# Kernel start: loads in another order, weight folds as scheduled steps, new step orders on all engines

### Which function is being tuned?

```python
h = relu(layernorm(x)); x = x + L0(adj, h)   # GAT, 4 heads of 128, elu, then 1 head of 256
h = relu(layernorm(x)); x = x + L1(h, adj)   # 3 x (attention, layernorm, gelu FFN of 1024, layernorm)
h = relu(layernorm(x)); x = x + L2(h, adj)   # 1 attention
h = relu(layernorm(x)); x = x + L3(h, adj)   # dot-product attention, elu
# attention of L0: e = leaky_relu(asrc[s] + adst[d]); masked softmax over s; weighted sum of xl = h @ W
# asrc = (h @ W1).a_src, folded into h @ (W1 a_src); likewise adst and the second layer's W2
```

### Which lines change?

The loads are issued in another order: x of unit 0, W1 and the two rows of attention vectors of the heads (`head_loads`), the adjacency of unit 0, x and adjacency of units 1 and 2, then the other rows of the first block and W2 (`row_loads`), then `loads`. Each group has its own semaphore. The fold into W1 becomes step `fold1` of unit 0's first graph behind its first statistics, that into W2 `fold2` in its first head; the old step `fold` is now `fold3`. GpSimd's addition of two rows becomes step `sum`. The reduces write their unused products to `waste` instead of Z, and the rows for the second layer go to another place in G. The words of all five engines are new; unit 0 comes first in each. The renaming of `fold` in the tables and waits is left out below, and of each word only the first line is shown.

```diff
             do("turn", 0, t - 1)
     do("norm", "n0", TILES - 1)
     do("turn", 0, TILES - 1)
+    if first:
+        do("fold1")
     do("cols1")
     do("maskT", 0)
     do("maskT", 1)
     do("rows", 0)
     do("xbias")
+    if first:
+        do("sum")
     do("values1", 0)
     every = HEADS * TILES
     do("max", 0, 0)
...
         if i:
             do("place", *divmod(i - 1, TILES))
             do("gather", *divmod(i - 1, TILES))
+        if first and (h, t) == (0, 2):
+            do("fold2")
         if t == 1 and h + 1 < HEADS:
             do("rows", h + 1)
         if t == 1 and h:
...
     for t in tiles:
         do("values2", t)
     if first:
-        do("fold")
+        do("fold3")
     attention(HEADS, lambda t: do("stat", "n1", t))
     for t in tiles:
         do("norm", "n1", t)
...
 def unit_steps(u):
 
 
-    s = [("load", (), 0), ("fetch", (), 0)]
+    s = [("fetch", (), 0), ("load", (), 0)]
     for g in range(GRAPHS[u]):
         more = g + 1 < GRAPHS[u]
         for name, n in graph_steps(u == 0 and g == 0):
...
 MERGES = {
-    "SP": ("2211000000111122220000111122220000111122220000102101100222001212"),
-    "POOL": ("2222202110111000012002201022002202201010101022220011110111100000000002010110110011100000000221122100"
...
-    "ACT": ("2222222020120222222222001120021102222222222222220022220022020000011010222222011011010001111111200100"
...
-    "PE": ("qrstevwxqrstungxbkteqwvrxseqtvrsheatgrxefdoruxflajgdnpkmjgnpeabovxmjofshrafhtrvlfrarivebcqfmjtqvbtcx"
...
-    "DVE": ("2222200000111121222222222222222202222220002220000222222210001111100000012111122000000222222200022211"
...
+    "SP": ("0011220000121112220000112112220000101210100222000012111222002121"),
+    "POOL": ("0000011111222220012000000000000002222210002222222200000111100002200110021111110001111111100000222221"
...
+    "ACT": ("0000000010020000000000000112200011221102100002000011200001100022000000222200000002222200000001001221"
...
+    "PE": ("abcdefghabcdungabcdhganujtpnebadhwnmbklfugabvduwqvtebhaftebfamodbqxfblufbwadecvripducbdfahkmjlvqhfhs"
...
+    "DVE": ("0000001111120200220200000000000000100000011100020000022200000000222200000000001121100022022200000002"
...
+        s_w1 = sem("block_0_rows_weights_loaded")
...
         nc.disable_value_cache = True
         block = ctx.enter_context(nc.Block())
         flat_heads = "h f -> (h f)"
-        first_loads = [
+
+        head_loads = [
             (W1[:, :, :], w1.rearrange("(k p) n -> p k n", p=P)),
             (G[0][:, 0:D1], as1.rearrange(flat_heads).partition_broadcast(P)),
             (G[0][:, D1:2 * D1], ad1.rearrange(flat_heads).partition_broadcast(P)),
-            (G[0][:, 2 * D1:2 * D1 + D], as2.rearrange(flat_heads).partition_broadcast(P)),
-            (G[0][:, 2 * D1 + D:2 * D1 + 2 * D], ad2.rearrange(flat_heads).partition_broadcast(P)),
-            (W2[:, :, 0:D], w2.rearrange("(k p) n -> p k n", p=P)),
+        ]
+        row_loads = [
             (b1row[:, :], b1.partition_broadcast(P)),
             (b2row[:, :], b2.partition_broadcast(P)),
+            (W2[:, :, 0:D], w2.rearrange("(k p) n -> p k n", p=P)),
+            (G[0][:, R:R + D], as2.rearrange(flat_heads).partition_broadcast(P)),
+            (G[0][:, R + D:R + 2 * D], ad2.rearrange(flat_heads).partition_broadcast(P)),
             (hbrow[:, :, :], be1.partition_broadcast(P)),
             (G[UNITS - 1][:, 0:LAYERS * D].rearrange("p (l d) -> p l d", d=D), fb2.partition_broadcast(P)),
         ]
...
                     if g:
                         sp.wait_ge(*product("haT", u, (KC - 1,), g - 1))
                     sp.dma_start(edges(u), adj_v[g * UNITS + u]).then_inc(s_adj[u], 16)
+                    if g == 0 and u == UNITS - 1:
+                        for dst, src in row_loads:
+                            sp.dma_start(dst, src).then_inc(s_w1, 16)
+                        for dst, src in loads:
+                            sp.dma_start(dst, src).then_inc(s_w, 16)
                 elif name == "fetch":
                     if g:
                         sp.wait_ge(*by("DVE", "out", u, (T - 1,), g - 1))
                     sp.dma_start(X[u][:, :, :], x_v[g * UNITS + u]).then_inc(s_x[u], 16)
                     if g == 0 and u == 0:
-                        for dst, src in first_loads:
+                        for dst, src in head_loads:
                             sp.dma_start(dst, src).then_inc(s_w0, 16)
-                    if g == 0 and u == UNITS - 1:
-                        for dst, src in loads:
-                            sp.dma_start(dst, src).then_inc(s_w, 16)
                 elif name == "projections":
                     sp.wait_ge(*product("down", u, (LAYERS - 1, T - 1), g))
                     for i, src in enumerate((w3t, attn3)):
...
                 pool.affine_select(out=m[:, :], in_=m[:, :], compare_op=ALU.not_equal, fill=v, base=0,
                                    pattern=[[-1, P]], channel_multiplier=1).then_inc(s_const, 1)
             pool.wait_ge(s_const, 4)
-            pool.wait_ge(s_w0, 16 * len(first_loads))
-            pool.tensor_tensor(hbrow[:, :, :], hbrow[:, :, :],
-                               G[UNITS - 1][:, 0:LAYERS * D].rearrange("p (l d) -> p l d", d=D), ALU.add).then_inc(s_const, 1)
+
             for name, u, n, g in ORDERS["POOL"]:
                 if name == "mask":
                     pool.wait_ge(*by("DVE", "mask", u, (), g))
...
                                        ALU.mult).then_inc(s_pool, 1)
                 elif name == "xbias":
                     pool.wait_ge(*by("ACT", "norm", u, ("n0", T - 1), g))
+                    if g == 0:
+                        pool.wait_ge(s_w1, 16 * len(row_loads))
                     for t in range(T):
                         ins = pool.tensor_tensor(X[u][:, t, :], X[u][:, t, :], b2row[:, :], ALU.add)
                     ins.then_inc(s_pool, 1)
+                elif name == "sum":
+                    pool.wait_ge(s_w1, 16 * len(row_loads))
+                    fb2rows = G[UNITS - 1][:, 0:LAYERS * D].rearrange("p (l d) -> p l d", d=D)
+                    pool.tensor_tensor(hbrow[:, :, :], hbrow[:, :, :], fb2rows, ALU.add).then_inc(s_pool, 1)
...
                         pool.wait_ge(*product("turn", u, (l + 1, T - 1), g))
                     if (l, t, g) == (0, 0, 0):
                         pool.wait_ge(s_w, 16 * len(loads))
-                        pool.wait_ge(s_const, 5)
+                        pool.wait_ge(*by("POOL", "sum", 0, (), 0))
                     h = HX[u][:, t, 0:D]
                     pool.tensor_tensor(h, R1(u, t), g1row[:, l, :], ALU.mult).then_inc(s_pool, 1)
                     pool.wait_ge(*by("POOL", name, u, n, g, "mul"))
...
                     b = begin(by("ACT", "norm", u, (of, t), g))
                     transposes(b, [normed_place(u, of, t)[:, c * P:(c + 1) * P] for c in range(KC)])
                 elif name == "cols1":
-                    b = begin(by("ACT", "turn", u, (0, T - 1), g), (s_fold, KC * 2 * HEADS + T * 2))
+                    b = begin(by("ACT", "turn", u, (0, T - 1), g), by("DVE", "fold1", 0, (), 0))
                     for t in range(T):
                         for k in range(KC):
                             ins = pe.matmul(b[:, t * 2 * HEADS:(t + 1) * 2 * HEADS],
...
                     ins.then_inc(s_pe, 1)
                 elif name == "values1":
                     t = n[0]
-                    b = begin(by("ACT", "turn", u, (0, T - 1), g), (s_w0, 16 * len(first_loads)))
+                    b = begin(by("ACT", "turn", u, (0, T - 1), g), (s_w0, 16 * len(head_loads)))
                     product_of(b[:, 0:D1], [HT(u, 0, k)[:, t * P:(t + 1) * P] for k in range(KC)],
                                [W1[:, k, :] for k in range(KC)])
                 elif name == "rows":
...
                     transposes(b, [head_tile(u, t, n[0]) for t in range(T)])
                 elif name == "values2":
                     t = n[0]
-                    b = begin(by("ACT", "turn1", u, (T - 1,), g))
+                    b = begin(by("ACT", "turn1", u, (T - 1,), g), by("DVE", "fold2", 0, (), 0))
                     product_of(b[:, 0:D + 2], [H1T(u, k)[:, t * P:(t + 1) * P] for k in range(T)],
                                [W2[:, k, :] for k in range(T)])
...
 
         @block.vector
         def _(dve):
-            dve.wait_ge(s_w0, 16 * len(first_loads))
             folds = 0
-            junk = Z[0][:, 0, :].bitcast(BF16)
-            for k in range(KC):
-                for c in range(2 * HEADS):
-                    h = c % HEADS
-                    dve.tensor_tensor_reduce(junk[:, 0:HF], W1[:, k, h * HF:(h + 1) * HF],
-                                             G[0][:, (c // HEADS) * D1 + h * HF:(c // HEADS) * D1 + (h + 1) * HF],
-                                             1.0, 0.0, ALU.mult, ALU.add, wa1[:, k, c:c + 1]).then_inc(s_fold, 1)
-                    folds += 1
-                    dve.wait_ge(s_fold, folds)
```

(156 more changed lines are left out.)

91 lines of the change are left out of this document (32 added, 59 removed).

### What did one profiled run look like?

The page is one execution under the profiler, slowest core; times in us unless marked ns, Lnnn a source line. Parts: engine busy times, 40 slices in busy tenths (PEclk is TensorE's granted clock), DMA queues, the critical chain, the costliest instruction groups (busy, mean ns, idle before and its releaser), DMA issues.

```text
span 3510.6 us, 47945 instructions
## 1 busy us (share of the span) xinstructions
PE 3283.2 (94%) x15776; PEld 2439.9 (70%) x15776; DVE 1862.5 (53%) x6914; ACT 2411.1 (69%) x3995; POOL 1345.6 (38%) x3576
## 2 busy tenths in 40 slices
PE   1999999898999999999999999998999999999998
PEld 1786766767667677776767767677776767776665
DVE  2665444645545555654554546565544657654445
ACT  1957557778687696678768757778766567865654
POOL 2015453432425434424442543422445422345352
PEclk9999999999999999999999999999999999999999
DMA  5000000000000000000000000000000110000000
GB/s 186 1 1 1 1 7 25 7 31 1 25 1 7 24 7 13 19 20 6 7 25 1 7 31 13 19 25 1 1 1 7 36 38 13 1 1 7 7 7 18
DMA packets 42632, 56.56 MB, mean 16 GB/s; under 512 B 2576, under 2 KB 32144, under 8 KB 42384
## 3 DMA queue, kind: packets, MB, share of 16 engines
q1 hardware_dynamic: 42384, 53.51, 4.8%
HBM read 45.11 MB, written 8.39 MB: 15 GB/s over the span
## 4 chain that ended last, share of the span: by engine, by line
PE 64%; ACT 15%; POOL 9%; DVE 8%; issue 3%; SPq 1%; DMA 0%; DVEq 0%; ACTq 0%
PE ring L818 54%; PE ring L813 9%; ACT Z L763 3%; ACT Z L755 2%; ACT L763 2%; POOL norm_c L670 2%; ACT L780 2%; ACT Z L768 2%; DVE Z L1019 1%; POOL HX L708 1%; DVE stats L978 1%; POOL HX L706 1%; DVE Z L1000 1%; ACT V L780 1%; POOL norm_c L672 1%
## 5 line engine op out<-in xcount | busy, mean ns | idle before, releaser
L667 POOL TENSOR_TENSOR norm_c<-mv,c_eps 128x1 f32<-128x1 f32 x640 | 136.4, 213 | 1664.6 <-DVE mv L980 1015.8
L818 PE MATMUL ring<-HX,Z 128*128 128x257 f32 x3072 | 738.7, 385 | 20.1 <-ACT Z L768 17.0
L818 PE MATMUL ring<-Z,FW 128*128 128x512 f32 x1536 | 698.8, 596 | 3.2 <-ACT Z L734 2.8
L818 PEld LDWEIGHTS ring<-HX,Z 128*128 128x128 f32 x3072 | 564.6, 191 | 117.7 <-ACT Z L768 28.9
L763 ACT ACTIVATE Z<-Z,cols 128x512 f32<-128x512 f32 x640 | 456.6, 717 | 107.8 <-DVE cols L1033 51.4
L818 PEld LDWEIGHTS ring<-Z,FW 128*128 128x128 f32 x1536 | 281.3, 191 | 281.0 <-issue 270.0
L755 ACT ACTIVATE Z<-Z,ab 128x512 f32<-128x512 f32 x576 | 409.4, 716 | 67.5 <-DVE cols L1019 66.8
L813 PE MATMUL ring<-ident,Z 128*128 128x128 f32 x2560 | 387.5, 278 | 63.4 <-ACT Z L763 59.1
L1046 DVE RECIPROCAL rden<-ring 128x1 f32<-128x1 f32 x640 | 105.1, 164 | 624.5 <-PE ring L818 622.4
L813 PEld LDWEIGHTS ring<-ident,Z 128*128 128x128 f32 x2560 | 305.8, 143 | 184.5 <-ACT Z L763 114.6
L768 ACT ACTIVATE Z<-ring 128x512 f32<-128x512 f32 x640 | 370.4, 586 | 52.6 <-PE ring L813 51.9
(11 more groups left out here) (107 smaller groups left out, 5350.0 us busy)
## 6 DMA issues: line engine op xcount, KB each, us to landing
V<-in_adj SPq DMA_DIRECT2D x16, 1024.0 KB, 5.4
X<-in_x SPq DMA_DIRECT2D x16, 512.0 KB, 4.8
out<-G SPq DMA_DIRECT2D x16, 512.0 KB, 3.2
FW<-in_L_gnn_W SPq DMA_DIRECT2D x6, 1024.0 KB, 10.7
V<-in_L_gnn_W SPq DMA_DIRECT2D x16, 256.0 KB, 2.9
V<-in_L_gnn_attn SPq DMA_DIRECT2D x16, 256.0 KB, 3.2
W<-in_L_gnn_W SPq DMA_DIRECT2D x2, 512.0 KB, 10.5
s_row<-in_L_gnn_attn_w SPq DMA_DIRECT2D x6, 128.0 KB, 9.6
```

Source lines behind the costliest of these rows:

```text
L667: pool.tensor_tensor(c[:, 0, t:t + 1], mv[u][:, t, 1:2], c_eps[:, :], ALU.add).then_inc(s_pool, 1)
L818: ins = pe.matmul(b, left, right, start=(k == 0), stop=(k == len(lhs) - 1))
```

### How fast was the old version?

| what | value |
|---|---|
| median of three runs | 3514.24 us |
| the profiled execution's own time | 3512.35 us |
| its span | 3510.6 us |
| PE (matmul) busy | 3283.2 us, 94% |
| PE weight load busy | 2439.9 us, 70% |
| ScalarE busy | 2411.1 us, 69% |
| VectorE busy | 1862.5 us, 53% |
| GpSimd busy | 1345.6 us, 38% |
| chain that ended last, by engine | PE 64%, ScalarE 15%, GpSimd 9%, VectorE 8%, issue 3% |
| DMA share, first of 40 slices, then the rest | 50%, then 0 to 10% |

### Did it help?

Run time went down by 3.4%.

The changed kernel takes 3392.95 us (median of 4 runs, 3390.56 to 3398.66) against 3514.84 us before: ratio 0.9655, 95% interval 0.9639 to 0.9672, that is 122 us less. The forecast was 3460 us.

What follows compares the result with a forecast made beforehand. The prediction took TensorE to bound the kernel nearly everywhere except the exposed start. Some 55 us gained there, with new orders moving the sum some 15 us either way, gave 3460 us against 3514.84 us before, range 3440 to 3482.

Steps and rivals of the forecast that it cites:

- That TensorE bounds the kernel except at the start: Whole kernel: TensorE is the limit nearly everywhere, but idle at the start until 69.25 us.
- That the start is exposed and each microsecond of an earlier first graph comes off the end: Kernel start: steady work near 18 to 20 us instead of 76 us, a gain of some 55 us.
- may give back a few microseconds: Behind the early start: the pipeline fills with one unit at first, since the other units' data land by some 21 us.
- That the new orders move the time by some 15 us either way: Middle of the kernel: new orders act on remaining waits, the largest 57.1 us behind ScalarE's exponentials; some 15 us either way.
- The way to a loss: Steps placed where inputs come late: waits more than double, eating the 55 us; about 3525 us, chance of slower 0.02.

### Why was the prediction right in direction and wrong in size?

The main cause of the 122 us is the new step orders, not the new start. With the new loads and folds but the step orders of before, the kernel took 3468.9 us: the start gains 45 us (3514 to 3469), and the orders 76 us (3469 to 3393). With the new orders and VectorE held until all weights had landed, so that its first products with the folded weights began 45.4 us later, it took 3437.9 us, 45 us more than the changed kernel. That kernel keeps some 10 us of the earlier start (its products begin at 66.15 us, against 76.42 us before), so behind a late start the orders are worth 66 to 76 us; they are the larger part either way.

**That TensorE bounds the kernel except at the start: right.** It is busy 94% of the span before and 96% after. But the chain that ended last ran through it for only 64% of the span before, and 67% after: when the kernel ended hung on the other engines' work too.

**That the start is exposed and each microsecond of an earlier first graph comes off the end: right, and mis-sized.** The forecast had a gain of 55 us and steady work from 18 to 20 us on. The products with the folded weights began at 20.80 us instead of 76.42 us, 55.6 us earlier, as forecast. But with the old orders they began 51.4 us earlier (25.05 us), the first finished graph was stored 44.7 us earlier, and the kernel ended 45 us earlier: 6.7 us went before that first store. The forecast named this, "may give back a few microseconds", and did not take it off its sum.

**That the new orders move the time by some 15 us either way: this step failed.** They gained 76 us. The forecast named one row for it, the 57.1 us that TensorE waits for exponentials, gave no working from there to 15 us, and held a loss to be as likely as a gain. That row alone fell by 22.0 us. Two things were missing.

First, the other waits: TensorE was idle 227.4 us before (span less busy time), about 76 us of it in the first 100 us, so some 151 us were left for better orders. From old to new orders, both with the new loads and folds, the idle time fell from 179.9 to 134.7 us, 5.7 us of it in the first 100 us.

Second, the clock. This table has one profiled execution of each kernel, up to 4.4 us off the median (us; idle is span less busy; clock lost is span times one minus the mean granted clock, whose rounding leaves 1.7 us either way):

| kernel | span | TensorE busy | idle | granted clock | clock lost |
|---|---|---|---|---|---|
| before | 3510.6 | 3283.2 | 227.4 | 0.984 | 56.2 |
| new start, old orders | 3465.8 | 3285.9 | 179.9 | 0.983 | 58.9 |
| changed | 3388.8 | 3254.1 | 134.7 | 0.992 | 27.1 |
| changed, 40 table loads more | 3443.0 | 3285.6 | 157.4 | 0.984 | 55.1 |

In the first three rows busy time less lost clock is 3227.0 us, in the last 3230.5 us (3223.0 us in the kernel with VectorE held): the same work to within a few microseconds, so nearly all that differs in busy time goes with the clock. Between the orders, idle time fell by 45.2 us and busy time by 31.8 us, together the 77.0 us of the spans. The start saved idle time only: 47.5 us of it, with the lost clock about the same.

**Why the new orders wait less.** With the gelu replaced by a function that needs no table load, the two orders still stood 48 us apart (3409.4 against 3361.5 us): that part is the places of the steps themselves, spread over many kinds of wait. The other 28 us of the 76 go with the table loads. How much of them is the number of loads and how much their places is not shown: the kernel before with 40 of its 315 loads removed, as many as the change removes, gained 12 us, while 40 loads put among the exponentials of the changed kernel cost 47 us. Within 5 us behind the places, TensorE waited for ScalarE's exponentials or copies at 7 of 20 places in the first case (11.7 us, ahead of the removal) and at 14 of 20 in the second (24.4 us).

**The way to a loss**, that waits behind exponentials more than double, did not come: they fell from 57.1 to 35.1 us.

Left open: which engine's list has which share of the 48 us. The new lists depend on one another, and no hybrid of old and new lists was tried.

### What carries over to other kernels?

When a change reorders the lists of all engines, size it from all idle time of the bounding engine, and add what its clock would give back; here the largest single wait, 57.1 us, was less than the 76 us gained. An early start may be worth less than the time by which the first products move: 45 us of 51.4 us with the old orders, 44.9 us of 45.4 us with the new. Do not price a table load at its own length without looking at what waits behind it: the same 1.28 us was worth 0.3 us where TensorE waited behind 7 of 20 places, and 1.2 us where it waited behind 14 of 20.

### What did the runs show of the hardware?

In this stretch the granted clock of TensorE falls near its waits and is still low when work is there again. Stretches of the changed kernel (columns: from:to, length, busy us and instructions of TensorE, its weight loads, VectorE, ScalarE, GpSimd, then the clock, DMA share, GB/s):

```profile
45.00:50.00 5.00, 2.99 (x14) 2.28 (x15) 4.07 (x16) 5.00 (x13) 2.79 (x4) 0.78 1.01 363
50.00:55.00 5.00, 5.00 (x26) 5.00 (x27) 0.54 (x3) 1.68 (x3) 2.78 (x4) 0.54 0.39 129
55.00:60.00 5.00, 5.00 (x44) 3.94 (x44) 3.75 (x17) 4.79 (x8) 0.00 (x0) 1.00 0.01 2
```

From 45 to 50 us TensorE was busy 2.99 us of 5. From 50 to 55 us it was busy all the time at a mean clock of 0.54, nearly all of it at the lower level of 1.2 GHz, and at 2.4 GHz again in the next stretch. A waiting TensorE thus pays twice. In the kernel with 40 more table loads, 22.7 us more of idle time than in the changed kernel came with 31.5 us more of busy time (profiled executions).

A switch of ScalarE's table took 1.28 us: the load at 580.63 us began 0.02 us behind the end of the copy ahead of it, and the gelu behind it at 581.92 us. The Trainium skill ("ScalarE: Activation LUTs", section "What ACT_TABLE_LOAD costs") states about 1283 ns for the load and a drain of about 1380 ns beside it, 2.66 us in all. The load agrees with the trace; of a drain of that length nothing is seen here, neither ahead of the load nor behind it.
